# A 17-tap convolution of two graphs at once, by three half-length filters on every second node, with the first layers and the end rescheduled

**Profiler page.** The page is one execution under the profiler, slowest core; times in us unless marked ns, Lnnn a source line. Parts: engine busy times, 40 slices in busy tenths (PEclk is TensorE's granted clock), DMA queues, the critical chain, the costliest instruction groups (busy, mean ns, idle before and its releaser), DMA issues.

```text
span 148.3 us, 3270 instructions; the slowest of 8 cores (146.5 to 148.3 us)
## 1 busy us (share of the span) xinstructions
PE 134.2 (90%) x1100; PEld 113.7 (77%) x1100; DVE 103.0 (69%) x364; ACT 98.3 (66%) x227; POOL 68.2 (46%) x98
## 2 busy tenths in 40 slices
PE   6989787899989999999999999999999999899640
PEld 2376665899979898998996989999788878589330
DVE  6137755599588966989665577998579794678241
ACT  3347286693394579999997999986668745266210
POOL 2056772895507942222308502038930079993202
PEclk9999999999999999999999999999999999999955
DMA  3799994000000000000000000001000000000110
GB/s 102 162 269 316 309 326 152 5 0 0 4 0 2 0 4 0 0 2 0 4 0 0 7 0 0 0 7 35 0 0 4 0 0 4 0 0 3 39 35 35
DMA packets 4052, 6.78 MB, mean 46 GB/s; under 512 B 450, under 2 KB 2372, under 8 KB 3908
## 3 DMA queue, kind: packets, MB, share of 16 engines
q1 hardware_dynamic: 4036, 6.57, 14.7%
HBM read 6.05 MB, written 0.52 MB: 44 GB/s over the span
## 4 chain that ended last, share of the span: by engine, by line
PE 72%; ACT 8%; DVE 6%; issue 5%; DMA 3%; POOL 2%; SPq 1%; POOLq 1%; DVEq 0%; ACTq 0%
PE layer_bank_b L1330 15%; PE turn_bank L1470 8%; PE score_bank L1446 5%; PE att_bank L1497 5%; DMA consts<-in_packed 3%; PE node_bank L1277 3%; PE node_bank L1285 2%; PE layer_bank_a L1361 2%; ACT weights L615 2%; PE turn_bank L1476 2%; PE node_bank L1292 2%; PE att_bank L1515 2%; PE node_bank L1218 1%; PE turn_bank L1260 1%; PE node_bank L1400 1%
## 5 line engine op out<-in xcount | busy, mean ns | idle before, releaser
L312 POOL TENSOR_SCALAR var_eps<-moments 128x2 f32<-128x2 f32 x16 | 3.7, 230 | 52.0 <-DVE moments L870 51.9
L1031 DVE CUSTOM_DVE_ANT_0 weights<-score_bank,mask 128x256 f32<-128x256 f32 x44 | 16.1, 420 | 4.6 <-PE score_bank L1446 2.4
L1470 PE MATMUL turn_bank<-consts,weights 128*128 128x128 f32 x112 | 17.2, 276 | 0.9 <-DVE lowest L1031 0.4
L607 ACT ACTIVATE score_bank<-adj_in,minus_we 128x512 f32<-128x512 f32 x22 | 14.8, 684 | 2.3 <-DVE lowest L1031 1.3
L615 ACT ACTIVATE weights<-weights,lowest 128x256 f32<-128x256 f32 x32 | 13.9, 502 | 1.7 <-DVE lowest L1031 1.7
L1470 PEld LDWEIGHTS turn_bank<-consts,weights 128*128 128x128 f32 x112 | 12.6, 140 | 2.9 <-issue 2.1
L314 POOL TENSOR_TENSOR rstd<-var_eps,minus_half 128x2 f32<-128x2 f32 x16 | 11.5, 717 | 1.3
L359 POOL TENSOR_TENSOR edge<-edge,mask 128x512 f32<-128x512 f32 x10 | 11.7, 1168 | 0.8
L624 ACT ACTIVATE weightsT<-turn_bank 128x512 f32<-128x512 f32 x12 | 7.2, 597 | 6.6 <-PE turn_bank L1476 6.4
L1225 PE MATMUL layer_bank_c<-idle 128*128 128x512 bf16 x27 | 8.8, 460 | 1.3 <-POOL idle L317 1.3
L1330 PE MATMUL layer_bank_b<-c_hi,conv_lo 128*128 128x256 f32 x68 | 9.6, 287 | 0.0
(11 more groups left out here) (236 smaller groups left out, 413.0 us busy)
## 6 DMA issues: line engine op xcount, KB each, us to landing
weightsT<-in_conv SPq DMA_DIRECT2D x1, 1088.0 KB, 12.0
adj_in<-in_adj SPq DMA_DIRECT2D x4, 256.0 KB, 6.4
adjT_in<-in_adjT SPq DMA_DIRECT2D x4, 256.0 KB, 9.7
xT_in<-in_xT SPq DMA_DIRECT2D x4, 128.0 KB, 6.3
x_in<-in_x SPq DMA_DIRECT2D x4, 128.0 KB, 10.1
consts<-in_packed SPq DMA_DIRECT2D x1, 512.0 KB, 8.8
out<-result SPq DMA_DIRECT2D x4, 128.0 KB, 1.7
consts<-in_packed SPq DMA_DIRECT2D x1, 384.0 KB, 13.0
```

Of the source, the lines that this page charges most:

```text
L607: act.activation(score_bank(a, h)[:], adj_in[:, a].rearrange("p t m -> p (t m)"), ACT.Copy, scale=minus_we[:, h:h + 1]).then_inc(ready["se ...
L1031: dve.tensor_tensor_reduce(out=weights[:, h % GH, cols], in0=score_bank(a, h)[:, cols], in1=bias[:, cols], scale=1.0, scalar=HUGE, op0=ALU ...
L1470: last = pe.matmul(turn_bank(a, h)[:, k * N + t * P:k * N + (t + 1) * P], weights[:, h % GH, t * N + k * P:t * N + (k + 1) * P], const("id ...
```

**Old kernel.**

| | before |
|---|---|
| time, median of 3 runs | 149.68 us (148.99 to 150.06) |
| the profiled execution's own time | 150.08 us |
| its span, slowest core | 148.3 us |
| TensorE matmuls busy | 134.2 us (90%), 1100 instructions |
| VectorE busy | 103.0 us (69%) |
| ScalarE busy | 98.3 us (66%) |
| GpSimd busy | 68.2 us (46%) |
| granted clock of TensorE, mean | 0.977 to 0.988 on the 8 cores |
| read from HBM | 6.05 MB |

**Task.**

```python
x = layernorm(x + L0(x, adj))   # gated: homophilous and heterophilous part, degree norm, elu
x = layernorm(x + L1(x, adj))   # GIN: adj @ x, two dense layers of 256 and 128
x = layernorm(x + L2(x))        # below
x = layernorm(x + L3(x, adj))   # attention of 8 heads of 16, edge bias, mask

# L2
h = relu(bn(conv1d(x.T, conv1_w)))            # 1 tap
h = bn(conv1d(h, conv2_w, pad=8))             # 17 taps, 128 -> 128 channels
x_conv = relu(h + x.T).T
A = exp(-dist(x @ w_se.T + b_se)); x_nmp = A @ relu(x @ w_msg.T + b_msg)
gi = concat(x_conv, x_nmp) @ w_ih.T + b_ih;   gh = x @ w_hh.T + b_hh
r, z = sigmoid(gi_r + gh_r), sigmoid(gi_z + gh_z)
out = (1 - z) * tanh(gi_n + r * gh_n) + z * x
```

**Modification.** The convolution takes two graphs at once. Its input is divided in nodes of even and of odd place (E and O), and its 17 taps in 9 even and 8 odd ones. Three filters of 9, 9 and 8 taps give both kinds of output: the sums of neighbouring taps on O, which both outputs share, the even taps on E - O, and the odd taps on the shifted E - O. Each matmul again has 256 moving columns (128 of each of two graphs). The eight sums of taps, the two differences and the splits of three streams in place of one are computed on the core. The even and the shared result lie in the halves of `lb`, the odd one in half of `la`, and `conv_residual` joins them.

Around it: the GIN layers use two PSUM banks in turn (`node`, `att`); the degree is a matmul against a column of ones (16 matmuls of one moving column) in place of a ScalarE pass over `adj` with a sum; `x` is no longer loaded, but turned on TensorE from `xT`; the gate's arithmetic is done before the aggregation lands; the "+ eps" of each norm is moved from GpSimd to VectorE; `adjT` and the convolution's weights are loaded ahead of `adj`, and the constants of the dense layers (512 KB) after `adj` of graph 0; many buffers are doubled or shared; the last graph ends tile by tile; and the step lists of all engines are reordered. The 27 warming matmuls are still 27, placed anew.

```diff
+FILTERS = [[TAPS + j for j in range(PAD)] + [TAPS - 1], list(range(0, TAPS, 2)), list(range(1, TAPS, 2))]
+SUMMED, EVEN, ODD = range(3)
...
+        def stream(u):
+            by_parity = c1[:].rearrange("p g (m q) -> p g m q", q=2)
+            return [by_parity[:, :, :, 1], taps_diff[:, 0], taps_diff[:, 1]][u]
...
-            def conv2_pass(w, c, taps):
-                for k in taps:
-                    last = pe.matmul(lb[:, 0:N], w[:, k * D:(k + 1) * D], c[:, k:k + N],
-                                     start=w is conv2_hi and c is c1_hi and k == 0, stop=w is conv2_lo and k == TAPS - 1)
+            def conv_pass(dst, u, k, w, taps, start=False, stop=False):
+                for j, block in enumerate(FILTERS[k]):
+                    last = pe.matmul(dst, w[:, block * D:(block + 1) * D], taps[:, k, :, j:j + HALF], start=start and j == 0,
+                                     stop=stop and j == len(FILTERS[k]) - 1, skip_group_check=True)
                 return last
...
+            def conv_odd(u):
+                pe.wait_ge(ready["msg"], 2 * u + 1)
...
+                conv_pass(la[:, N:2 * N], u, ODD, conv2_hi, taps_hi, start=True)
+                conv_pass(la[:, N:2 * N], u, ODD, conv2_hi, taps_lo)
+                conv_pass(la[:, N:2 * N], u, ODD, conv2_lo, taps_hi, stop=True).then_inc(ready["conv_odd_p"], 1)
...
+            def differences(u):
+                dve.wait_ge(ready["c1"], 2 * (u + 1))
...
+                dve.tensor_tensor(taps_diff[:, 0], by_parity[:, :, :, 0], by_parity[:, :, :, 1], ALU.subtract).then_inc(ready["taps_diff"], 1)
+                dve.tensor_tensor(taps_diff[:, 1, :, 0:HALF_PAD - 1], by_parity[:, :, 1:HALF_PAD, 0], by_parity[:, :, 0:HALF_PAD - 1, 1], ALU.subtract
+                                  ).then_inc(ready["taps_diff"], 1)
...
+            def degree(g):
...
+                for t in range(T):
+                    for k in range(T):
+                        last = pe.matmul(score[0][:, N + t:N + t + 1], adjT_in[:, g, k, t * P:(t + 1) * P], ones[:], start=k == 0, stop=k == T - 1)
...
             def front_aggregate(g):
...
+                for t in range(T):
+                    pe.transpose(turned[:, N + t * P:N + (t + 1) * P], xT_in[:, g, t * P:(t + 1) * P], const("ident"))
...
+        def gin_bank(n):
+            return (node, att)[n % 2]
...
 # SyncE, order of the loads
+            load_xT(0)
+            load_rows()
             load_consts(0, D, "w0_hom")
...
             load_adjT(0)
             load_xT(1)
+            load_split(0)
+            load_adjT(1)
+            load_adjT(2)
+            load_xT(2)
+            load_conv2()
+            load_xT(3)
+            load_adjT(3)
+            load_split(1)
+            load_adj(0)
+            load_split(2)
+            load_consts(LAYER_START, SPLIT_START, "layer_const")
             load_adj(1)
             load_adj(2)
...
 # TensorE, end of the list
-            turn_sums(3)
-            turn_o(3)
-            project(3)
+            residual_last(0)
+            residual_last(1)
+            turn_last_sums(0)
+            turn_last_sums(1)
+            turn_last_o(0)
+            turn_last_o(1)
+            project_last(0)
+            project_last(1)
```

More of the change, by code:

```diff
@@ L52, with gnn_stack_kernel @@
 TAP_PARTS = [range(0, 4), range(4, 8), range(8, 12), range(12, TAPS)]
-TAP_HALVES = [range(0, 8), range(8, TAPS)]
-CONV2_PARTS = [slice(taps.start * D, taps.stop * D) for taps in TAP_PARTS]
-def gnn_stack_kernel(nc, x, xT, adj, adjT, packed, rows, conv2, out):
+HALF = N // 2
+HALF_PAD = HALF + PAD
+CONV2_PARTS = [slice(taps.start * D, taps.stop * D) for taps in TAP_PARTS + [range(TAPS, TAPS + 4), range(TAPS + 4, TAPS + PAD)]]
+FILTERS = [[TAPS + j for j in range(PAD)] + [TAPS - 1], list(range(0, TAPS, 2)), list(range(1, TAPS, 2))]
+SUMMED, EVEN, ODD = range(3)
+def gnn_stack_kernel(nc, xT, adj, adjT, packed, rows, conv2, out):
     ctx = ExitStack()
@@ L230, in gnn_stack_kernel @@
         split_loaded = [sem(f"split{k}_loaded") for k in range(len(SPLIT_COLUMNS))]
-        loaded = {name: [sem(f"{name}{g}_loaded") for g in range(BATCH)] for name in ("adj", "adjT", "x", "xT")}
-        y_ready = [sem(f"y{k}_ready") for k in range(4)]
+        loaded = {name: [sem(f"{name}{g}_loaded") for g in range(BATCH)] for name in ("adj", "adjT", "xT")}
+        y_ready = {k: sem(f"y{k}_ready") for k in (0, 1, 3)}
         stats_ready = [sem(f"stats{k}_ready") for k in range(4)]
@@ L472, in split_conv2 @@
             def split_conv2(part):
-                act.wait_ge(ready["conv2_loaded"], 16)
+                if part < len(TAP_PARTS):
+                    act.wait_ge(ready["conv2_loaded"], 16)
+                else:
+                    act.wait_ge(ready["tap_sum"], part - len(TAP_PARTS) + 1)
                 cols = CONV2_PARTS[part]
                 act.activation(conv2_hi[:, cols], conv2_w[:, cols], ACT.Copy).then_inc(ready["conv2_hi"], 1)
[L477 to L481, removed]
             def front_hom(g):
@@ L529, in conv1_out, with round_taps @@
                 act.wait_ge(ready["conv1_p"], n + 1)
-                for dst, name in ((c1_hi[:, PAD:PAD + N], "c1_hi"), (c1[:], "c1")):
-                    act.activation(dst, lb[:, 0:N], ACT.Relu, bias=bn_bias[:, 0:1], scale=bn_scale[:, 0:1]).then_inc(ready[name], 1)
+                wait(act, "taps_lo", 3 * (n // 2))
+                act.activation(c1[:, n % 2, PAD:PAD + N], lb[:, (n % 2) * N:(n % 2 + 1) * N], ACT.Relu, bias=bn_bias[:, 0:1],
+                               scale=bn_scale[:, 0:1]).then_inc(ready["c1"], 1)
+            def round_taps(u, k):
+                if k == SUMMED:
+                    act.wait_ge(ready["c1"], 2 * (u + 1))
+                else:
+                    act.wait_ge(ready["taps_diff"], 2 * u + k)
+                wait(act, "conv_both_p", u)
+                wait(act, "conv_odd_p", u)
+                width = HALF_PAD - (k == ODD)
+                act.activation(taps_hi[:, k, :, 0:width], stream(k)[:, :, 0:width], ACT.Copy).then_inc(ready["taps_hi"], 1)
             def squares(n):
@@ L788, in _ @@
             keep_turned(2, 5)
+            round_x3T(3)
             keep_x3T(3)
@@ new lines, in front_mix @@
+                wait(dve, "mixed", g)
+                dve.tensor_tensor(hom_gated[:], turned[:, 0:N].rearrange("p (t d) -> p t d", t=T), gate_norm[:, g % 2], ALU.mult
+                                  ).then_inc(ready["hom_gated"], 1)
+                dve.wait_ge(ready["hom_gated"], g + 1)
+                dve.wait_ge(ready["kept_het"], g + 1)
+                dve.scalar_tensor_tensor(out=mixed[:, g % 2], in0=hom_gated[:], scalar=0.5, in1=kept_het[:, g % 2], op0=ALU.mult,
+                                         op1=ALU.subtract).then_inc(ready["mixed"], 1)
@@ L934, in embeddings, with split_taps @@
+            def split_taps(u, k):
+                dve.wait_ge(ready["taps_hi"], 3 * u + k + 1)
+                wait(dve, "conv_both_p", u)
+                wait(dve, "conv_odd_p", u)
+                width = HALF_PAD - (k == ODD)
+                dve.tensor_tensor(taps_lo[:, k, :, 0:width], stream(k)[:, :, 0:width], taps_hi[:, k, :, 0:width].bitcast(F32), ALU.subtract
+                                  ).then_inc(ready["taps_lo"], 1)
             def embeddings(n):
@@ L1085, in _ @@
+            gin_out(0)
             gin_out(1)
+            gin_norm(0)
+            gin_norm(1)
+            split_x2T(0)
+            front_norm(2)
+            split_x2T(1)
+            embeddings(0)
+            front_gates(3)
+            differences(0)
+            front_mix(3)
+            split_taps(0, 0)
+            split_taps(0, 1)
+            front_relu(3)
+            front_elu(3)
+            split_taps(0, 2)
+            setup_edges()
+            gin_out(2)
+            split_factors(0)
@@ L1234, in project_hom @@
                 last.then_inc(ready["hom_p"], 1)
+            def degree(g):
+                if g == 0:
+                    pe.wait_ge(ready["ones"], 1)
+                pe.wait_ge(loaded["adjT"][g], 16)
+                for t in range(T):
+                    for k in range(T):
+                        last = pe.matmul(score[0][:, N + t:N + t + 1], adjT_in[:, g, k, t * P:(t + 1) * P], ones[:], start=k == 0, stop=k == T - 1)
+                last.then_inc(ready["deg"], 1)
             def project_het(g):
@@ L1256, in front_aggregate @@
                 pe.wait_ge(ready["hom_in"], T * (g + 1))
-                wait(pe, "hom_het", T * g)
+                wait(pe, "relu_part", g)
+                if g == 0:
+                    pe.wait_ge(ready["front_const"], 16)
+                for t in range(T):
+                    pe.transpose(turned[:, N + t * P:N + (t + 1) * P], xT_in[:, g, t * P:(t + 1) * P], const("ident"))
                 for t in range(T):
@@ new lines, in conv_even @@
+            def conv_even(u, part):
+                if part == 0:
+                    pe.wait_ge(ready["c1"], 2 * (u + 1))
+                    if u == 0:
```

(51 more changed lines are left out.)

963 lines of the change are left out of this document (513 added, 450 removed).

**Effect.** The kernel now needs 2.9% more time.

The kernel takes 153.8 us (median of 4 runs, 153.18 to 154.54) where the kernel before takes 149.44 us in the same comparison: a ratio of 1.0286, interval 1.0252 to 1.0321. It is slower by 4.4 us, and the forecast was 143.5 us. In some executions of any kernel the cores of one die run at a lower clock and take longer; ratios leave these out, medians of a run do not.

The account below looks back on a forecast made before the run. The prediction took TensorE to bound the kernel where the convolution stands. From 149.7 us it took 5.7 for fewer matmuls and 1.5 for the end, and added 1.0 for the start: 143.5 us, range 140.5 to 147.0.

Parts of the forecast that it names:

- 48 fewer at 0.119 us take 5.7 us off the path: Convolution on TensorE: 156 matmuls per core in place of 204 were to shorten the kernel by 5.7 us.
- the upper half of the range: Between 60 and 80 us: ScalarE, busy 18.69 of 20 us, may turn part of TensorE's gain into waits.
- If nothing else fills the gap: Condition on the convolution's 5.7 us gain: no other work takes the TensorE time that 48 fewer matmuls free.
- I count 1 us lost: Start of the kernel: later constants and waiting for two graphs, against overlap and 0.5 MB less loaded, cost 1 us net.
- The other-side story: First convolution 4 us late for both graphs, ScalarE takes back 4 us mid-kernel: about 150.5 us; slower by over 1%: 0.05.
- The end by tiles: End of the kernel: residual's addition off the chain, projection wait halved, two tiles' steps overlapped; 1.5 us gained in all.
- The projection's 1.24 us: End of the kernel: the wait for the projection, 1.24 us, which working by tiles was to halve.

**Why the prediction was wrong.**

**The main cause.** The kernel is slower because the attention of graph 0, with which the longest stage of the pipeline begins, starts 13.4 us later (66.8 us in place of 53.4). The stage itself, up to the last product of weights and values, is only 8.0 us shorter (77.4 in place of 85.4), and the end 2.3. In every run of the rearranged kernel with its 156 convolution matmuls that stage lasted 77.1 to 77.5 us on all eight cores, whether it began at 66.0 us or at 76.9 (79.9 with 48 matmuls put back, 77.1 with 48 fewer), so each microsecond lost ahead of it was lost at the end. The pairing takes two graphs' first layers and both halves of their convolution ahead of graph 0's second layer, and the rearranged lists take all four graphs through GIN before graph 0's attention, where two had gone through it before. On top of that the front has new TensorE work. Together TensorE is busy 12.2 us longer ahead of the first scores (5.4 of it GIN of two more graphs, 3.3 the degree by matmuls, 3.0 more products of graph 1, 1.1 messages, 0.9 the turning of `x` and 0.9 other turning, against 1.8 less convolution), and VectorE 13.5 us longer. The moved work is given back in the stage behind, the new work and the waits are not.

That much the two traces show. Which single part sets the late start is not settled, and it may be none: with VectorE relieved of 4.0 us the front was as long, and with 24 convolution matmuls fewer in it 0.5 us shorter. With the constants loaded early and the lists ordered anew, on a core that kept its full clock, the convolution began 2.5 us sooner than on the same core of the kernel after and the first scores no sooner (66.6 and 66.4 us). Taking the wait for the second graph away besides moved the convolution by another 0.6 us, and the scores not forward at all. It may be that TensorE's and VectorE's chains are about equally long there; no run took work from both at once. The degree's matmuls were not taken out alone, and neither was the early GIN of graphs 2 and 3: the lists that put these two graphs later opened gaps of their own and lost clock (9% over the kernel before).

**"TensorE bounds the kernel where the convolution stands ... 48 fewer at 0.119 us take 5.7 us off the path, if nothing else fills the gap."** This is the first of two steps that failed, and it was the largest term. The number of matmuls was right, and so was their price as TensorE's time: counted up to the next matmul, the convolution fell from 25.5 to 19.8 us. But it was not a price in time of the kernel. The kernel before with 48 of them left out, and no other edit, gained 0.7 us (ratio 0.9954, 0.9918 to 0.999). TensorE's share of the chain of waits went from 72% to 48% at once, and that of ScalarE and VectorE together from 14% to 34%. The engine idled only 0.3 of 20 us because it had always something ready, not because all waited for it: ScalarE, which I noted at 18.69 of 20 us, was the evidence, and I had put it in the upper half of the range in place of in the sum. In the changed kernel 48 more cost 5.1 us by the medians and 5.9 by the ratios, and 48 fewer brought 0.8: in this pipeline added work cost its full price and removed work paid almost nothing, so a padded kernel can't price a removal.

**"If nothing else fills the gap."** It was filled: TensorE's whole busy time rose from 134.2 to 137.1 us. Among what filled it are the 16 degree matmuls of one column, 3.3 us of TensorE's time, for which the sum had nothing; the turning of `x`, which it named, took 0.9.

**"I count 1 us lost" at the start.** This is the second step that failed. The direction was right, the size was not: the first convolution matmul came 9.6 us late and the first scores 13.4. An estimate by subtraction: 149.4 us, less 0.7 for the matmuls and 1.8 for the end, leaves 6.9 us to get to the measured 153.8, if the terms add up. So of the 10.3 us between forecast and measurement 5.0 belong to the matmuls' price and about 5.9 to this term, while the end gave 0.3 back. The reason given for the 1 us was wrong as well. The first dense layer did begin late, at 23.9 us in place of 17.9, and its constants did land later than foreseen, at 22.4 us and not at 20 (512 KB issued at 9.9 us; 4.2 MB stand ahead of them in the list and not 4.8, but by the GB/s slices about 5.3 MB had been moved by then). But with the constants landing at 18.6 us the layer still began at 23.0 to 24.1 us: TensorE came to it when the aggregations ahead of it in its list had ended. The sum compared one load and one layer, and asked what the first convolution waits for and not when the attention can begin.

The other-side story (the first convolution 4 us late for want of both graphs, ScalarE takes back 4) had the direction of both parts. The start was more than twice as late, and the want of both graphs, taken away, did not bring the attention forward.

**The end by tiles, 1.5 us.** Right in its mechanism, and nearly in its size. From the last product to the last instruction the slowest core takes 7.17 us in place of 9.47, 2.3 us less, but 0.5 of that is clock. The projection's 1.24 us, from which the term was made, was read on a core whose granted clock had just fallen to 0.50 (the lower of TensorE's two levels, 1.2 GHz); the seventh value is the clock:

```profile
142.00:144.00 2.00, 1.15 (x4) 0.85 (x4) 0.78 (x3) 0.00 (x0) 0.00 (x0) 0.50 0.19 66
```

On core 2 of the same execution, at 1.00, the same four records took 0.71:

```profile
140.70 0.71 PE L1515 MATMUL att_bank<-consts,oT_all 128*128 128x128 f32 x4 [0.47 <-ACT oT_all L635]
```

Five of the eight cores of the kernel before took 8.9 to 9.0 us for this tail, and all eight after the change 7.2: 1.8 us less. The last graph's tiles overlap as foreseen:

```profile
144.30 0.39 ACT oT L683
...
144.74 0.45 PE score_bank L1739 x2
145.45 0.29 DVE o L1196
...
146.24 0.33 PE turn_bank L1744
146.57 0.43 PE node_bank L1757 x2
...
149.02 0.41 DVE xT_in L1210
```

The projection on this chain takes 0.43 us, for one tile, and the addition on VectorE is gone from it.

**What to carry to other kernels.**

An engine that is 90% busy and has 72% of the chain of waits can still be worth almost nothing to relieve, when two others stand right behind it: before forecasting from a removal, leave the work out of the old kernel and look at the time (48 matmuls, 5.7 us by their price, 0.7 us measured). Put a date on the start of the last long stage, before and after, and count what every engine must do ahead of it; pairing two items to save work in the middle delays the first one. Small matmuls are priced by their instruction, not by their columns. And look at the granted clock of a row before its duration goes into a sum.

**What the runs showed of the hardware.**

A matmul with one moving column is not nearly free: the 32 records of the degree took 240 ns each on average, against 275 ns for a record of 128 columns of the same type. Counted up to the start of the next record it is 3.3 us for the 32 (0.10 us each), and 0.9 us for the 8 of 128 columns that turn `x` (0.11 us each).

A VectorE instruction can stretch beside a GpSimd one. The timeline of the kernel after has the same normalisation of two 128 x 128 tiles twice within a microsecond or so, here with GpSimd's operations in a second fence:

```profile
31.73 0.60 DVE L946 TENSOR_SCALAR x<-y,moments,rstd 128x128 f32<-128x128 f32 x2 [0.32 <-POOL rstd L329]
...
32.69 2.10 DVE L946 TENSOR_SCALAR x<-y,moments,rstd 128x128 f32<-128x128 f32 x2
...
35.83 0.46 DVE L959 TENSOR_SCALAR gate_norm<-weights,norm 128x128 f32<-128x128 f32 x2
```

```profile
30.98 1.39 POOL L329 TENSOR_TENSOR rstd<-var_eps,minus_half 128x2 f32<-128x2 f32 x2 [0.57 <-DVE var_eps L940]
32.31 0.86 POOL L347 TENSOR_TENSOR adj_diag<-adjT_in,eps_ident 128x128 f32<-128x128 f32 x2
33.14 1.57 POOL L362 TENSOR_TENSOR conv_lo<-weightsT,conv_hi 128x640 fp32r<-128x640 f32 x1
34.79 1.97 POOL L389 TENSOR_SCALAR mask<-adj_in 128x512 bf16<-128x512 f32 x1
```

The first took 0.60 us, with GpSimd at a power of 128 x 2 elements; the second took 2.10 us beside GpSimd's two larger operations of two inputs each, and ended (32.69 + 2.10 = 34.79 us) within 0.1 us of the longer one (33.14 + 1.57 = 34.71). TensorE idled 0.98 us for it ahead of GIN's aggregation of graph 2. Not every GpSimd operation does this: beside the mask, of one tensor input and 1.97 us, the two operations at 35.83 took 0.46 us, where they took 0.48 with GpSimd idle (at 14.21 us).

The Trainium skill, page "SBUF — State Buffer", section "SBUF: two separate sides", says that VectorE and GpSimd share a port pair that is "an exclusive lock, not a bandwidth split": whichever starts first has it for its whole instruction, and on VectorE's side that is one in a 2-port performance mode or with two SBUF inputs. The stretched pair agrees with that rule; the operations beside the small power and beside the mask were not blocked, whatever GpSimd's instruction took.

The clock falls on some cores and not on others in the same stretch of one program. On the profiled core of the kernel after it was 0.79 in the mean from 32 to 40 us (0.50 from 35.0 to 38.5), and on core 0 of the same execution 1.00:

```profile
32.00:40.00 8.00, 6.63 (x33) 5.65 (x34) 6.52 (x17) 5.35 (x14) 6.55 (x9) 0.79 0.00 1
```

```profile
32.00:40.00 8.00, 6.73 (x45) 5.61 (x46) 7.58 (x15) 6.14 (x17) 7.78 (x10) 1.00 0.01 3
```

Before it fell, TensorE had waited 0.98 us for the stretched normalisation; core 0 had waited 0.97 us at the same step and kept its clock, so that wait alone does not decide it. The eight records of the aggregation behind it then took 1.93 us, and 1.16 on core 0. In the run with lists ordered anew core 0 was at 0.61 in that stretch, and its span was 3.7 us longer than that of core 7, which kept 1.00 (154.9 and 151.2 us); there TensorE had not waited longer than 0.46 us at a time from 22 us on when the clock fell at 33.7 us.
